# A fused two-layer kernel: when the first layer's expert weights are loaded, which engine scales the normed rows, and where the residual rows are read back

**Profiler page.** The page is one execution under the profiler, slowest core; times in us unless marked ns, Lnnn a source line. Parts: engine busy times, 40 slices in busy tenths (PEclk is TensorE's granted clock), DMA queues, the critical chain, the costliest instruction groups (busy, mean ns, idle before and its releaser), DMA issues. The chain is left out here.

```text
span 1122.2 us, 19114 instructions
## 1 busy us (share of the span) xinstructions
PE 899.3 (80%) x6262; PEld 768.7 (68%) x6263; DVE 710.9 (63%) x1688; ACT 540.5 (48%) x1375; POOL 247.2 (22%) x246
## 2 busy tenths in 40 slices
PE   3704999999999775499999991879975239999996
PEld 2403888888888565388888880666664128899985
DVE  4608588888888554467776653555464756667662
ACT  0004688998899322355556641421122036665462
POOL 1300111101110000133333320034201043444532
PEclk9956799999999885699999996785555559999999
DMA  8283000000000134455556635400044014554521
GB/s 244 60 249 110 1 2 1 0 0 0 0 0 0 34 97 113 163 166 174 182 187 187 179 69 114 164 19 1 1 97 145 0 52 106 153 162 113 123 29 19
DMA packets 69181, 98.55 MB, mean 88 GB/s; under 512 B 12530, under 2 KB 56706, under 8 KB 68834
## 3 DMA queue, kind: packets, MB, share of 16 engines
q1 hardware_dynamic: 57618, 82.13, 23.9%
q0 software_dynamic: 11520, 15.88, 7.8%
HBM read 78.35 MB, written 21.87 MB: 89 GB/s over the span
## 5 line engine op out<-in xcount | busy, mean ns | idle before, releaser
L689 ACT ACTIVATE probs<-psum,neg_max 128x165 f32<-128x165 f32 x384 | 139.6, 483 | 25.6 <-DVE neg_max L592 24.9
L592 DVE TENSOR_REDUCE neg_max<-psum 128x3 f32<-128x495 f32 x128 | 85.4, 668 | 43.5 <-PE psum L479 41.8
L354 PE MATMUL psum<-ident,xn 120*128 120x120 f32 x176 | 44.1, 398 | 83.2 <-DVE xn L334 83.2
L1268 PE MATMUL psum<-w,e_hT 128*128 x448 | 101.4, 379 | 1.1 <-ACT e_hT L1305 1.1
L1983 PE MATMUL psum<-e_xT,e_w_parts 128*128 128x512 f32 x384 | 92.5, 400 | 2.1 <-DVE e_xT L2050 2.1
L1305 ACT ACTIVATE e_hT<-psum,b1T 128x128 f32<-128x128 f32 x224 | 61.0, 384 | 68.7 <-PE psum L1258 68.6
L354 PEld LDWEIGHTS psum<-ident,xn 120*128 120x128 f32 x176 | 34.4, 237 | 87.0 <-DVE xn L334 86.6
L1996 PE MATMUL psum<-e_w_parts,e_hT_high 128*128 128x256 f32 x512 | 93.9, 284 | 0.0
L1268 PEld LDWEIGHTS psum<-w,e_hT 128*128 128x128 f32 x448 | 83.0, 190 | 11.5 <-issue 1.3
L1250 PE MATMUL psum<-w_split,e_xT 128*128 128x512 f32 x336 | 86.4, 407 | 3.5 <-DVE w_split L957 2.4
L1983 PEld LDWEIGHTS psum<-e_xT,e_w_parts 128*128 128x128 f32 x384 | 72.8, 191 | 19.6 <-issue 2.5
(11 more groups left out here) (275 smaller groups left out, 2019.7 us busy)
## 6 DMA issues: line engine op xcount, KB each, us to landing
w_raw<-in_w SPq DMA_DIRECT2D x28, 1024.0 KB, 4.9
expert_w<-in_w SPq DMA_DIRECT2D x16, 1024.0 KB, 7.5
w<-in_w SPq DMA_DIRECT2D x8, 1024.0 KB, 12.1
h<-h SPq DMA_DIRECT2D x6, 720.0 KB, 8.5
h<-h SPq DMA_DIRECT2D x6, 600.0 KB, 5.6
normed_rows<-xn SPq DMA_DIRECT2D x4, 720.0 KB, 9.4
out<-h SPq DMA_DIRECT2D x1, 2640.0 KB, 15.6
normed_rows<-xn SPq DMA_DIRECT2D x4, 600.0 KB, 8.5
```

The costliest lines, as they stand in the source:

```text
L354: last = pe.transpose(ps[:, XB + t % BANKS, c * TP:(c + 1) * TP], m.xn[:, t, c * 128:(c + 1) * 128], m.ident[0:TP, 0:TP])
L592: dve.tensor_reduce(nmax[:, u % 4, :], ps[:, ST + u % 4, 0:3 * SEQ] .rearrange("p (s t) -> p s t", s=3), AX.X, ALU.max, negate=True)\
L689: x = act.activation(p[:, u % 4, :, s], ps[:, ST + u % 4, s * SEQ:(s + 1) * SEQ], ACT.Exp, bias=nmax[:, u % 4, s:s + 1])
L1268: last = pe.matmul(ps[:, YB + n, 0:D], hT[:, c, :], w2f[:, bass.ds(e * (FK * D) + c * D, D)], start=(c == 0), stop=(c == FK - 1))
```

**Old kernel.**

| what | us |
|---|---|
| time, median of 3 runs | 1113.51 (1108.91 to 1113.87) |
| the profiled execution's own time | 1123.99 |
| its span | 1122.2 |
| TensorE busy | 899.3 (80%) |
| VectorE busy | 710.9 (63%) |
| ScalarE busy | 540.5 (48%) |
| GpSimd busy | 247.2 (22%) |
| mean granted TensorE clock | 0.849 of full |

**Task.**

```python
def _layernorm(x, axis=-1, eps=1e-05):
    m = jnp.mean(x, axis=axis, keepdims=True)
    v = jnp.var(x, axis=axis, keepdims=True)
    return (x - m) / jnp.sqrt(v + eps)
...
    # _L0_attn_ref: 16 heads of 16, keys and values through a 64-wide latent, rotary factors
        scores = jnp.einsum('bhqd,bhkd->bhqk', q, k) / np.float32(np.sqrt(HD))
        attn = jax.nn.softmax(scores, axis=-1)
        out = jnp.einsum('bhqk,bhkd->bhqd', attn, v)
...
        return out @ wo.T
...
    # _L0_ffn_ref: top-1 of 8 experts, 256 -> 1024 -> 256
        red = x @ w_red
        logits = red @ wg_n.T
        gates = jax.nn.softmax(logits, axis=1)
        idx = jnp.argmax(gates, axis=1)
        h = jax.nn.gelu(jnp.einsum('td,edf->etf', x, w1) + b1[:, None, :], approximate=False)
        y = jnp.einsum('etf,efd->etd', h, w2) + b2[:, None, :]
...
    # _L1_attn_ref: one head, swish projections, laplacian attention with a causal relative bias
        attn = laplacian_attn_fn(sim)
        return jnp.einsum('bij,bjd->bid', attn, v)
...
    # _L1_ffn_ref: each of 8 experts takes its 512 best rows
        logits = xf @ router_w + router_b
        G, idx = jax.lax.top_k(scores.T, K)
        h1 = jax.nn.relu(jnp.einsum('ekh,ehf->ekf', toks, w1) + b1[:, None, :])
        y = jnp.zeros_like(xf).at[idx.reshape(-1)].add(contrib)
...
    h = _L0_tok_ref(x, ...)
    h = jnp.concatenate([h, txt], axis=1)
    h = h + _L0_attn_ref(_layernorm(h, axis=-1), ...)
    h = h + _L0_ffn_ref(_layernorm(h, axis=-1), ...)
    h = h + _L1_attn_ref(_layernorm(h, axis=-1), ...)
    h = h + _L1_ffn_ref(_layernorm(h, axis=-1), ...)
    return h
```

**Patch.** The eight `w2` loads move from the end of the token stage into the first attention's block, on SyncE. The normalisation uses five groups instead of four; a new small tile `shift` holds -mean x rstd, and ScalarE scales the rows as rstd x h + shift. With `shared=True` ("_0", "_2" and "_3") 9 of the 22 tiles are still scaled by VectorE; in "_1" ScalarE scales all 22. VectorE inverts a group's deviations after two tiles of the next group's statistics, and ScalarE copies a transposed tile out two tiles behind its scaling. The read-back of `h` moves from the start of "_2" to the end of the first expert layer, behind a wait for all the added rows, and the first `w1` split moves from routing to the expert layer.

```diff
@@ -25,6 +25,7 @@
 PT, NPT = 2 * NPATCH, B // 2
 KP = PATCH // 128
 GROUPS = (range(0, 5), range(5, 11), range(11, 16), range(16, 22))
+NORM_GROUPS = (range(0, 5), range(5, 11), range(11, 16), range(16, 19), range(19, 22))
 DK = D // 128
 NH, HD = 16, 16
 LAT = 64
@@ -139,8 +140,6 @@
                         ts = GROUPS[g]
                         sp.dma_start(m.h[:, ts.start:ts.stop], h0_t[:, ts.start:ts.stop]).then_inc(m.h_in[g], 16)
 
-                for dst, src in m.expert_loads:
-                    sp.dma_start(dst, src).then_inc(m.expert_in, 16)
 
             @block.tensor
             def _(pe):
@@ -279,7 +278,7 @@
                 norm_tokens(1)
 
 
-def normalise(nc, sem, m, tag, source=None, source_pe=None, use_pe=None, on_sync=None, loads=1):
+def normalise(nc, sem, m, tag, source=None, source_pe=None, use_pe=None, on_sync=None, loads=1, shared=False):
 
 
 
@@ -294,17 +293,29 @@
         mv = sb("mean_var", [TP, NT, 2])
         std = sb("std", [TP, NT])
         rstd = sb("rstd", [TP, NT])
+        shift = sb("shift", [TP, NT])
         eps = sb("eps", [TP, 1])
-        eps_set, h_ready, st_done, mv_done, std_done, rstd_done, xn_ready, xp_ready, xT_ready = (
-            sem(n + tag) for n in ("eps_set", "h", "st", "mv", "std", "rstd", "xn", "xp", "xT"))
+        eps_set, h_ready, st_done, mv_done, std_done, rstd_done, shift_done, xn_scalar, xn_vector, xp_ready, xT_ready = (
+            sem(n + tag) for n in ("eps_set", "h", "st", "mv", "std", "rstd", "shift", "xn_scalar", "xn_vector", "xp", "xT"))
         ps = m.ps
         XB, BANKS = 2, 4
-        last_group = len(GROUPS) - 1
+        last_group = len(NORM_GROUPS) - 1
+        on_vector = [t for ts in NORM_GROUPS for t in (ts[3:] if len(ts) > 3 else ts[2:])] if shared else []
+        on_scalar = [t for t in range(NT) if t not in on_vector]
+
+        def wait_scaled(eng, t):
+
+            n = sum(a <= t for a in on_vector)
+            eng.wait_ge(xn_scalar, t + 1 - n)
+            if n:
+                eng.wait_ge(xn_vector, n)
+
+        loaded_at = {ts.start: g for g, ts in enumerate(GROUPS)}
         with nc.Block() as block:
             if on_sync is not None:
                 @block.sync
                 def _(sp):
-                    on_sync(sp, h_ready, xn_ready)
+                    on_sync(sp, h_ready, wait_scaled)
 
             @block.vector
             def _(dve):
@@ -312,33 +323,34 @@
 
 
                 def statistics(g):
-                    if source is None:
-                        dve.wait_ge(m.h_in[g], 16 * loads)
-                    else:
-                        for t in GROUPS[g]:
+                    for i, t in enumerate(NORM_GROUPS[g]):
+                        if source is not None:
                             source(dve, t, h_ready)
-                    for t in GROUPS[g]:
-                        if source is not None:
                             dve.wait_ge(h_ready, t + 1)
+                        elif t in loaded_at:
+                            dve.wait_ge(m.h_in[loaded_at[t]], 16 * loads)
                         dve.bn_stats(st[:, t, :], m.h[:, t, :]).then_inc(st_done, 1)
-                    for t in GROUPS[g]:
+                        if i == 1 and g >= 1:
+                            invert(g - 1)
+                    for t in NORM_GROUPS[g]:
                         dve.wait_ge(st_done, t + 1)
                         dve.bn_aggr(mv[:, t, :], st[:, t, :]).then_inc(mv_done, 1)
 
-                def scale(g):
-                    a, b = GROUPS[g].start, GROUPS[g].stop
+                def invert(g):
+                    a, b = NORM_GROUPS[g].start, NORM_GROUPS[g].stop
                     dve.wait_ge(std_done, g + 1)
                     dve.reciprocal(rstd[:, a:b], std[:, a:b]).then_inc(rstd_done, 1)
                     dve.wait_ge(rstd_done, g + 1)
-                    for t in GROUPS[g]:
-                        dve.tensor_scalar(m.xn[:, t, :], m.h[:, t, :], mv[:, t, 0:1], rstd[:, t:t + 1],
-                                          ALU.subtract, ALU.mult).then_inc(xn_ready, 1)
-
-                statistics(0)
-                for g in range(last_group):
-                    statistics(g + 1)
-                    scale(g)
-                scale(last_group)
+                    dve.scalar_tensor_tensor(shift[:, a:b], mv[:, a:b, 0], -1.0, rstd[:, a:b], ALU.mult, ALU.mult)\
+                       .then_inc(shift_done, 1)
+                    for t in NORM_GROUPS[g]:
+                        if t in on_vector:
+                            dve.tensor_scalar(m.xn[:, t, :], m.h[:, t, :], mv[:, t, 0:1], rstd[:, t:t + 1],
+                                              ALU.subtract, ALU.mult).then_inc(xn_vector, 1)
+
+                for g in range(last_group + 1):
+                    statistics(g)
+                invert(last_group)
 
             @block.tensor
             def _(pe):
@@ -347,7 +359,10 @@
                         source_pe(pe, t, h_ready)
 
                 def turn(t):
-                    pe.wait_ge(xn_ready, t + 1)
+                    if t in on_vector:
+                        pe.wait_ge(xn_vector, on_vector.index(t) + 1)
+                    else:
+                        pe.wait_ge(xn_scalar, on_scalar.index(t) + 1)
                     if t >= BANKS:
                         pe.wait_ge(xT_ready, t - BANKS + 1)
                     for c in range(DK):
@@ -361,13 +376,13 @@
                         use_pe(pe, t)
 
 
-                for t in (*GROUPS[0], *GROUPS[1]):
+                for t in (*NORM_GROUPS[0], *NORM_GROUPS[1]):
                     make(t)
                 for g in range(last_group + 1):
-                    ahead = list(GROUPS[g + 2]) if g + 2 <= last_group else []
-                    for n, t in enumerate(GROUPS[g]):
+                    ahead = list(NORM_GROUPS[g + 2]) if g + 2 <= last_group else []
+                    for n, t in enumerate(NORM_GROUPS[g]):
                         turn(t)
-                        for later in ahead[n * len(ahead) // len(GROUPS[g]):(n + 1) * len(ahead) // len(GROUPS[g])]:
+                        for later in ahead[n * len(ahead) // len(NORM_GROUPS[g]):(n + 1) * len(ahead) // len(NORM_GROUPS[g])]:
                             make(later)
                         if t >= 2:
                             use(t - 2)
@@ -377,22 +392,32 @@
             @block.scalar
             def _(act):
                 def deviation(g):
-                    a, b = GROUPS[g].start, GROUPS[g].stop
+                    a, b = NORM_GROUPS[g].start, NORM_GROUPS[g].stop
                     act.wait_ge(mv_done, b)
                     act.activation(std[:, a:b], mv[:, a:b, 1], ACT.Sqrt, bias=eps[:, 0:1]).then_inc(std_done, 1)
 
-                def keep(g):
-                    for t in GROUPS[g]:
-                        act.wait_ge(xp_ready, t + 1)
-                        act.copy(m.xT[:, :, t * TP:(t + 1) * TP],
-                                 ps[:, XB + t % BANKS, 0:DK * TP].rearrange("p (c t) -> p c t", c=DK)).then_inc(xT_ready, 1)
+                def scale(t):
+                    act.activation(m.xn[:, t, :], m.h[:, t, :], ACT.Identity, bias=shift[:, t:t + 1], scale=rstd[:, t:t + 1])\
+                       .then_inc(xn_scalar, 1)
+
+                def keep(t):
+                    act.wait_ge(xp_ready, t + 1)
+                    act.copy(m.xT[:, :, t * TP:(t + 1) * TP],
+                             ps[:, XB + t % BANKS, 0:DK * TP].rearrange("p (c t) -> p c t", c=DK)).then_inc(xT_ready, 1)
 
                 act.wait_ge(eps_set, 1)
                 deviation(0)
-                for g in range(last_group):
-                    deviation(g + 1)
-                    keep(g)
-                keep(last_group)
+                for g in range(last_group + 1):
+                    act.wait_ge(shift_done, g + 1)
+                    for t in NORM_GROUPS[g]:
+                        if t in on_scalar:
+                            scale(t)
+                        if t >= 2:
+                            keep(t - 2)
+                    if g < last_group:
+                        deviation(g + 1)
+                keep(NT - 2)
+                keep(NT - 1)
 
 
 def attend0(nc, sem, m):
@@ -435,6 +460,11 @@
             step(B - 1, 1, False, True)
 
         with nc.Block() as block:
+            @block.sync
+            def _(sp):
+                for dst, src in m.expert_loads:
+                    sp.dma_start(dst, src).then_inc(m.expert_in, 16)
+
             @block.tensor
             def _(pe):
                 def project_latents(t, first=False):
@@ -708,7 +738,7 @@
     y_ready = sem("wo_ready")
     ps = m.ps
 
-    def on_sync(sp, h_ready, xn_ready):
+    def on_sync(sp, h_ready, wait_scaled):
         sp.dma_start(m.w_red[:], d["w_red"].rearrange("(c p) n -> p c n", p=128)).then_inc(m.w_red_in, 16)
         sources = (d["wg"], d["spread16"], d["diag_mask"], d["iota8"].to_broadcast([TP, E]),
```

(26 more changed lines are left out.)

**Estimate beforehand.** Bound by stage ends and chains between engines, not any engine's total. Terms 22 - 2 + 9 + 3 + 2 = 34 us took 1113.5 to about 1080 us, range 1067 to 1094.

**Outcome.** Faster: a run takes 3.2% less time than it did.

The change brings the kernel from 1113.69 us (median of 4 runs, 1108.91 to 1113.92) to 1078.90 us (median of 4, 1068.83 to 1082.78): a ratio of 0.9684, with a 95% interval of 0.9607 to 0.976. Run again on another chip it took 1079.29 us against 1119.55, 0.9705 (0.959 to 0.9819).

A forecast was written before the change was run, and what follows sets the result against it.

The forecast's parts named there:

- The loads hold nobody up in attention: End of the token stage: eight expert loads moved into the first attention, where SyncE and DMA are idle; 22 us gained.
- The 1 us set aside for waiting on the last read-backs: Token stage: the last two read-backs of rows, issued just ahead of the loads, may cost about 1 us of waiting.
- The first normalisation loses 2 us: In "_0": 22 copies, 13 scalings at about 0.39 us and five round trips give about 20 us against 18.
- the five round trips: In "_0": ScalarE's exchanges with VectorE, counted within the about 20 us forecast for the stage, with no separate size.
- The normalisation behind the first attention gains 9 us: In "_1": tile-by-tile statistics and ScalarE scaling shrink most of TensorE's row waits, and its clock holds longer; 9 us gained.
- The third reason: In "_1": TensorE's clock, which falls after its waits for rows, should hold longer; part of the 9 us gain.
- The read-back before the last barrier gains 3 us: In "_2": VectorE waited 5.52 us for rows; issuing their read-back before the stage's barrier removes about 3 us.
- The first split and the last normalisation bring 1 us each: First w1 split and "_3": shorter lead-ins gain about 1 us each; transposes in "_3" stay bound by TensorE's low clock.
- The strongest way to the other side: Transfers slow attention's start and ScalarE stalls 8 us in each of four normalisations, giving 1115 us; no chance of its own.

**Why the prediction was right, and where its terms were not.**

The prediction was 1080 us, 34 us gained, and the kernel took 1078.9 (before: 1113.7). Run once more on a second chip, where the experiments ran too, it took 1079.29 us against 1119.6. The main cause is the move of the eight 1 MB expert loads. In the kernel before, the token stage could not end until SyncE had issued them, and the next stage began 24.80 us after the last read-backs' issue; with the loads in the first attention it began 1.43 us after it, 23.4 us earlier. With this edit alone the kernel took 1091.95 us against 1119.62, ratio 0.9758 (0.9685 to 0.9831). The second cause is the normalisation behind the first attention, 54.4 to 38.2 us; the new normalisations alone gave 1108.42 against 1119.62, ratio 0.9882 (0.9837 to 0.9926).

Step by step:

- **The loads hold nobody up in attention: 22 us gained.** Right, 23.4 measured. The 1 us set aside for waiting on the last read-backs was not paid, since VectorE came to those rows at 66.9 us, 5.9 us behind the end of their issue, and found them there. Attention took 272.8 us with the loads issued through its first 20 us, and 273.8 without them; with this edit alone it took 273.9.
- **The first normalisation loses 2 us, as ScalarE's scalings cost about as much as its copies, 0.39 us.** The loss was 1.5 us, from 18.6 us, which the prediction rounded to 18, to 20.1. By its records a scaling is dearer: ScalarE's scaling of a tile in SBUF is recorded with 0.60 us, its copy out of PSUM with 0.35.

```profile
L400 ACT ACTIVATE xn<-h,shift,rstd 120x256 f32<-120x256 f32 x13 | 7.6, 599 | 2.4 <-DVE shift L344 2.4
L405 ACT COPY xT<-psum 128x240 f32<-128x240 f32 x22 | 7.3, 351 | 1.0 <-PE psum L369 0.7
```

  But these records overlap: where ScalarE does a scaling and a copy in turn, the pair repeats every 0.75 us (scalings start at 68.03, 68.77 and 69.52), and the estimate gives 0.78 for the pair. The price was right; what the five round trips cost was never priced by itself. The Trainium skill's page "Perfetto Trace Analysis", section "DVE / Act Engine Instruction (TENSOR_ADD, Activation, etc)", says that operations of ScalarE and VectorE on SBUF carry a fixed extra cost per instruction on trn2. The two rows agree in direction, the scaling from SBUF being the longer, but it also covers 256 columns to the copy's 240 and takes its scale and bias from tiles, and no run here separates these. With all scaling on VectorE this stage took 19.3 us instead of 20.1, so the handing over accounts for 0.8 of the 1.5 us.
- **The normalisation behind the first attention gains 9 us, by statistics tile by tile, scaling on ScalarE and a clock that holds longer.** This is the term that was mis-sized most, 16.2 us measured, and of the three reasons given for it one was wrong and one not enough. With all scaling returned to VectorE the stage took 38.6 us, so ScalarE's scaling did nothing. With the statistics still tile by tile but the inversion of a group's deviations (the reciprocal and the shift, which release the group's scaling) put back behind the whole next group's statistics it took 57.3 us, and the kernel 1098.28 us against 1079.29. So it is the early inversion, after two tiles of the next group, which the prediction did not name; the statistics tile by tile gain nothing without it, and whether it would do without them was not run. Late, VectorE serves adds and statistics for which TensorE has first to make products, and ScalarE and TensorE stand waiting for the group's scale meanwhile (ScalarE 21.6 us in all, against 4.8; TensorE 7.7, against 0.7). The third reason, the clock, was right: the mean granted clock of the stage was 0.71 with the late inversion, 0.78 before, 0.90 in the change, and of the 16.2 us gained 6.8 are TensorE's shorter busy time for the same instructions and 9.4 its shorter idleness. The Trainium skill's page "TensorE: Matmul & The Clock Gate", section "HAM oscillation — how this bites in real kernels", describes such a pattern for waits on transfers, which recur with each tile and after each of which the engine starts slow. The trace of the kernel before agrees in part: around the second of its three waits for rows (2.69 us) a pair of transposes went from 0.40 us to 0.66, behind the third (3.08 us) it took 0.43 us and only 2 us later 0.64, and behind the first (3.42 us) it stayed at 0.37 to 0.42.
- **The read-back before the last barrier gains 3 us.** Measured: 5.9 us up to the first statistics (15.5 to 9.6 us from the last scatter; with the new normalisations alone and the read-back left in place it took 15.3). The wait for the rows fell by 4.7 us, from 5.52 to 0.83, and the stage began 1.2 us sooner after the last scatter. The third normalisation itself became 1.5 us longer, 0.9 of it by handing rows to ScalarE (20.9 instead of 21.8 us with all scaling on VectorE), so 4.4 remain.
- **The first split and the last normalisation bring 1 us each.** Wrong. The split had cost nothing where it stood: the next stage's first transpose comes 5.2 to 5.5 us after GpSimd's last gather with or without it, and the split fitted in there. Moved, it delays the first expert product from 1.7 to 4.3 us after the stage's start, 2.6 us lost; with it put back that lead-in was 1.7 us again. The last normalisation stayed at 30.0 us, and its first transpose came 4.9 us after its start instead of 5.0: the lead-in hardly changed.
- **The strongest way to the other side: transfers slow the start of attention, and ScalarE stalls at each group, 8 us in each normalisation.** Neither came. Attention did not lengthen, two normalisations became 1.5 us longer each, one stayed and one became shorter. ScalarE did wait for the shift at all five groups behind the first attention, 4.8 us in all, but TensorE waited only 0.7 us for its rows.

The stages add up to 41.4 us gained outside the second attention, against 34 predicted. The two times' medians are 34.8 us apart, with an interval of 27 to 44 us (1113.7 x 0.024 and x 0.0393), which holds both. What blurs them is the second attention, whose code is not touched: it took 112.4 us in the profile before, 98.6 and 107.2 in two profiles of the change, as the mean granted clock in it was 0.65, 0.79 and 0.71. If the other stages take in every launch what they take in these profiles, the medians leave it about 102 us before and 109 after (an estimate from the spans, which are 1.8 us below the times: 1111.9 - 1009.8 and 1077.1 - 968.4 us), and these 7 us hide the 7 us by which the forecast of the other stages was short. That the total fell so near the forecast is in part this luck. The prediction did not see this stage at all. Whether the change shifts the odds of that clock stays open: the kernel with the split put back had a median of 1064.4 us, 15 us less than the change on the same chip, of which the split explains about 2.6.

**What to carry to other kernels.**

Look at what the last engine of a stage does before the barrier: 8 MB of prefetch at the end of a stage made every engine wait for its issue, and the same prefetch at the start of the next long stage was free, but work moved out of a stage's end is only worth moving if that end waits for it. In a chain that goes over three engines by groups, look first at where the short operation that releases a group (here a reciprocal and a product of 0.2 us each) stands in its engine's order; behind work that itself waits for another engine it holds up all three. Of the two places tried, the earlier was worth 19 us in one stage (57.3 against 38.2), while which engine did the long operations was worth less than 1 in each. When launches of one kernel differ by more than an edit is worth, cut the profiles into stages and compare those that the edit touches.

**What the runs showed that was not expected.**

- The granted clock of the second attention differs from launch to launch. The same kernel took 98.6 and 107.2 us there, and its runs lie between 1068.83 and 1082.78 us with a mean clock of 0.873 down to 0.858; the kernel before lies between 1105.51 and 1126.58 on the second chip. In the profile of the change's quickest run the clock came back to full, 2.4 GHz, for 20 to 25 us in the middle of the stage; in the profile of the kernel before it stayed at half, 1.2 GHz, from 752 to 822 us, nearly to the stage's end. Five microseconds of each, 65 and 70 us into the stage:

```profile
735.25:740.25 5.00, 4.70 (x29) 3.38 (x29) 4.27 (x7) 1.22 (x2) 3.30 (x4) 1.00 0.00 0
```

```profile
781.77:786.77 5.00, 4.91 (x21) 3.32 (x20) 3.02 (x5) 0.46 (x2) 1.21 (x1) 0.50 0.00 0
```

  With TensorE busy for about the same time, 29 matrix instructions ran in the first and 21 in the second (not the same ones, so the ratio is rough). In both profiles TensorE had stood idle for much of some 10 us about 40 us into the stage (it was busy 1.76 of 5 us at 752 us before, 1.63 at 710 us after); what decides whether the clock then returns wasn't tried.
- With the inversion late, the normalisation behind the first attention was slower than in the kernel before (57.3 against 54.4 us), which had it late as well; yet before's code itself took 57.26 us there in the profile with only the loads moved, with a mean granted clock of 0.74 instead of 0.78, so these 3 us lie within what launches of one code differ by.
